# A selective scan on one core: where B is split and spread, where y is summed, and how softplus is capped

**Profiler page.** One profiled execution on the slowest core, in us unless ns is written; L12 is line 12 of the kernel. 1 busy time (PEld: TensorE's weight loads), 2 busy tenths in 40 slices (PEclk: granted clock), 3 DMA queues, 4 the chain that ended last, 5 costly groups with the idle time before them and its releaser, 6 DMA issues. The chain is left out here.

```text
span 22202.6 us, 274668 instructions
## 1 busy us (share of the span) xinstructions
PE 19030.7 (86%) x79688; PEld 9345.4 (42%) x79688; DVE 18284.8 (82%) x22051; ACT 11845.6 (53%) x24441; POOL 14382.1 (65%) x6459
## 2 busy tenths in 40 slices
PE   3999999989878888888888888888888888888877
PEld 2666666656543333333333333333333333333355
DVE  6777777764789999997888888899899888888866
ACT  1333333322127777775666665666666566666633
POOL 1222222212119999997888888999999888888822
PEclk9999999989989899898888888888899888888899
DMA  5000000016662222224444343333233344443477
GB/s 117 25 25 27 27 27 27 27 48 195 178 153 78 71 79 78 79 75 85 89 85 92 79 95 86 85 95 97 82 95 96 80 90 91 83 92 79 86 205 208
DMA packets 1862678, 1946.47 MB, mean 88 GB/s; under 512 B 1378876, under 2 KB 1700478, under 8 KB 1811072
## 3 DMA queue, kind: packets, MB, share of 16 engines
q1 hardware_dynamic: 1836800, 1819.19, 34.3%
q0 software_dynamic: 24576, 113.27, 1.3%
HBM read 1412.67 MB, written 519.64 MB: 87 GB/s over the span
## 5 line engine op out<-in xcount | busy, mean ns | idle before, releaser
L1576 PE MATMUL ybank<-prod,ident 128*128 128x384 f32 x18432 | 8168.9, 580 | 769.3 <-DVE yt L1863 760.2
L1852 DVE TENSOR_TENSOR_SCAN state<-decay,carry,drive_b 128x1154 f32<-128x1154 f32 x3072 | 8036.6, 2616 | 596.2 <-DVE drive_b L1835 574.2
L1809 POOL TENSOR_TENSOR prod<-state,cb 128x1152 f32<-128x1152 f32 x3072 | 7642.8, 2494 | 1363.9 <-DVE state L1852 1315.2
L1576 PEld LDWEIGHTS ybank<-prod,ident 128*128 128x128 f32 x18432 | 3652.0, 215 | 5367.5 <-issue 2474.4
L1661 ACT ACTIVATE decay<-delta,a_neg 128x384 f32<-128x384 f32 x9216 | 4962.0, 603 | 32.1 <-POOL delta L1779 24.6
L1835 DVE TENSOR_TENSOR drive_b<-du,bbank 128x1155 f32<-128x1155 f32 x3072 | 4195.7, 1366 | 791.9 <-PE bbank L1567 165.6
L1567 PE MATMUL bbank<-crow,sel 16*128 16x384 f32 x6144 | 2997.9, 569 | 580.2 <-DVE drive_b L1835 550.3
L1671 ACT ACTIVATE du<-carry 128x2 f32<-128x2 f32 x3072 | 631.2, 205 | 3711.3 <-DVE drive_b L1835 3652.5
L343 POOL TENSOR_TENSOR a_centred<-a_xin,a_mean 96x3072 f32<-96x3072 f32 x48 | 322.4, 6717 | 3454.0 <-DMA a_xin<-x 3454.0
L1567 PEld LDWEIGHTS bbank<-crow,sel 16*128 16x128 f32 x6144 | 968.6, 197 | 2027.2 <-DVE drive_b L1835 1314.4
L1557 PE MATMUL pbank<-dts,dtw 25*128 25x384 f32 x2304 | 1141.0, 577 | 708.2 <-ACT relu L1626 683.6
(11 more groups left out here) (159 smaller groups left out, 25018.0 us busy)
## 6 DMA issues: line engine op xcount, KB each, us to landing
cb<-c_rows SPq DMA_DIRECT2D x768, 768.0 KB, 7.8
u<-xc SPq DMA_DIRECT2D x96, 2304.0 KB, 18.8
ysum<-yt SPq DMA_DIRECT2D x96, 2304.0 KB, 10.8
yt<-ysum SPq DMA_DIRECT2D x72, 2304.0 KB, 21.5
c_rows<-xf SPq DMA_DIRECT2D x144, 480.0 KB, 12.9
s_xt<-x SPq DMA_DIRECT2D x12, 4608.0 KB, 28.9
a_xin<-x SPq DMA_DIRECT2D x48, 1152.0 KB, 7.2
x<-a_xin SPq DMA_DIRECT2D x48, 1152.0 KB, 5.6
```

What stands on the lines that cost most here:

```text
L1576: mm = pe.matmul(ybank[:, j, 0:LINE], ident[:, :], prod[n % 4][:, j, :], start=n == 0, stop=n == N - 1)
L1809: pool.tensor_tensor(prod[n % 4][:, :, :], state[n % 4][:, :, 0:LINE], cb[q % 2][:, n:n + 1, :].broadcast_to([128, NJ, LINE]), ALU.mult).t ...
L1852: sc = dve.tensor_tensor_scan(out=h, data0=a, data1=d, initial=carry[:, n, first:first + 1], op0=ALU.mult, op1=ALU.add)
```

**Old kernel.**

- time, median of 3 runs: 22209.75 us (22198.17 to 22250.03)
- the profiled execution: its time, its span: 22204.52 us, 22202.6 us
- busy share of the span: PE, DVE, POOL, ACT: 86%, 82%, 65%, 53%
- mean granted TensorE clock: 0.903 of full speed
- stretch 11000 to 13000 us: DVE, POOL, PE, ACT busy: 1753.01, 1757.95, 1712.36, 1278.46 us of 2000
- stretch 17000 to 19000 us: DVE, POOL, PE, ACT busy: 1730.81, 1739.96, 1692.91, 1268.84 us of 2000

**Reference program.**

```
delta = jax.nn.softplus(delta + delta_bias[None, :, :, None])
def step(h, inp):
    d, ut, bt, ct = inp
    h = jnp.exp(d[..., None] * A) * h + (d * ut)[..., None] * bt[:, :, None, :]
    y = jnp.einsum('bkdn,bkn->bkd', h, ct)
    return (h, y)
_, ys = jax.lax.scan(step, h0, (dl, ul, bl, cl))
return jnp.moveaxis(ys, 0, -1) + D[None, :, :, None] * u
```

**Change tried.**

- B: ScalarE writes B's rows as bf16 (part 0), GpSimd takes the rest, ScalarE writes that as bf16 (part 1), and GpSimd takes what remains (part 2). Three transfers stack the parts on 48 partitions (`b3`), and `spread_b` becomes one bf16 product over 48 rows in place of a float32 product over 16.
- y: TensorE loads `yt` into `ybank` with an identity product (`put_y`) ahead of the 8 products, and ScalarE copies the finished bank back to `yt`. The three additions on VectorE are gone.
- Softplus: min(t, 1/64) on GpSimd (`soft_low`) becomes two ScalarE operations, a relu of |x| - log 64 (`soft_cap`) and an exponential of its negative less log 64. `relu` no longer has a tile of its own but is written into `delta`. Some operations stand at other tiles.

```diff
+                    act.wait_ge(crow_ready, s + 1)
+                    act.activation(parts[q % 2][:, 0, :], crow[q % 2][0:B * N, :], ACT.Copy).then_inc(b_high, 1)
+
+                def middle(it, q):
+                    act.wait_ge(b_rest, at(it, q) + 1)
+                    act.activation(parts[q % 2][:, 1, :], rest[:, :], ACT.Copy).then_inc(b_mid, 1)
...
+                def b_residue(it, q):
+
+                    pool.wait_ge(b_high, at(it, q) + 1)
+                    if later(at(it, q)):
+                        pool.wait_ge(b_low, at(it, q))
+                    pool.tensor_tensor(rest[:, :], crow[q % 2][0:B * N, :], parts[q % 2][:, 0, :],
+                                       ALU.subtract).then_inc(b_rest, 1)
+
+                def b_last(it, q):
+                    pool.wait_ge(b_mid, at(it, q) + 1)
+                    pool.tensor_tensor(parts[q % 2][:, 2, :], rest[:, :], parts[q % 2][:, 1, :],
+                                       ALU.subtract).then_inc(b_low, 1)
...
+                def b_stack(it, q):
+
+                    s = at(it, q)
+                    wait(b_low, s + 1)
+                    for t in range(3):
+                        sp.dma_start(b3[q % 4][t * B * N:(t + 1) * B * N, :], parts[q % 2][:, t, :]).then_inc(b_in[q % 4], 16)
...
                     if n == 0:
-                        pe.wait_ge(crow_ready, at(it, q) + 1)
+                        pe.wait_ge(b_in[q % 4], b_loads(it, q))
...
                     pe.matmul(bbank[:, 0:LINE], sel[:, n].rearrange("r b d -> r (b d)"),
-                              crow[q % 4][0:B * N, :], start=True, stop=True).then_inc(b_ready, 1)
+                              b3[q % 4][:, :], start=True, stop=True).then_inc(b_ready, 1)
+
+                def put_y(it, q):
+
+                    i = q // SUBS % 2
+                    if q % SUBS == 0:
+                        pe.wait_ge(y_in[i], tiles(it + 1))
+                    for j in range(NJ):
+                        pe.wait_ge(y_done, at(it, q) * NJ + j + 1)
+                        pe.matmul(ybank[:, j, 0:LINE], ident[:, :], lines(yt[i], j, col, first_line(q)),
+                                  start=True, stop=False)
...
+                        if n == 2:
+                            put_y(it, q)
                         if n >= 2:
                             add_up(it, q, n - 2)
...
+                def soft_cap(it, q):
+
+                    act.wait_ge(dt_taken, (at(it, q) + 1) * NJ)
+                    if later(at(it, q)):
+                        act.wait_ge(delta_ready, at(it, q))
+                    act.activation(low[:, :, :], tail[:, :, :], ACT.Relu, bias=consts[:, 3:4]).then_inc(low_set, 1)
...
+                def soft_low(it, q):
+
+                    act.wait_ge(low_set, at(it, q) + 1)
+                    act.activation(low[:, :, :], low[:, :, :], ACT.Exp, scale=-1.0,
+                                   bias=consts[:, 3:4]).then_inc(low_ready, 1)
...
+                def take_y(it, q, j):
+                    i = q // SUBS % 2
+                    if j == 0:
+                        act.wait_ge(acc_done, (at(it, q) + 1) * N + 4)
+                    act.activation(lines(yt[i], j, col, first_line(q)),
+                                   ybank[:, j, 0:LINE].rearrange("p (l a b) -> p l a b", l=2, b=WS),
+                                   ACT.Copy).then_inc(y_done, 1)
...
+                        if before and n == TAKE:
+                            for j in range(NJ):
+                                take_y(*before, j)
                         if n < N - 2:
                             decays(it, q, n + 2)
                         elif one:
...
-                    pool.tensor_scalar(low[:, :, :], tail[:, :, :], SPLIT, None, ALU.min).then_inc(low_ready, 1)
...
-                def take_y(it, q, j):
-                    i = q // SUBS % 2
-                    if j == 0:
-                        if q % SUBS == 0:
-                            dve.wait_ge(y_in[i], tiles(it + 1))
-                        dve.wait_ge(acc_done, (at(it, q) + 1) * N + 4)
-                    v = lines(yt[i], j, col, first_line(q))
-                    dve.tensor_tensor(v, ybank[:, j, 0:LINE].rearrange("p (l a b) -> p l a b", l=2, b=WS),
-                                      v, ALU.add).then_inc(y_done, 1)
```

More of the change, by code:

```diff
@@ L60 @@
 SPLIT = 1 / 64
+LOG_SPLIT = 4.1588830833596715
 C0, C1, C2 = 0.9999999708, -0.49996632, 0.327558
@@ L1306, in scan_phase @@
         cb = [sb(f"cb{i}", [128, N, LINE]) for i in range(2)]
-        crow = [sb(f"crow{i}", [2 * B * N, LINE]) for i in range(4)]
+        crow = [sb(f"crow{i}", [2 * B * N, LINE]) for i in range(2)]
         delta = [sb(f"delta{i}", [128, NJ, LINE]) for i in range(2)]
@@ L1313, in scan_phase @@
         ln_one = sb("ln_one", [128, 2])
-        consts = sb("consts", [128, 3])
-        relu = sb("relu", [128, NJ, LINE])
+        consts = sb("consts", [128, 4])
+        parts = [sb(f"parts{i}", [B * N, 3, LINE], BF16) for i in range(2)]
+        b3 = [sb(f"b3_{i}", [3 * B * N, LINE], BF16) for i in range(4)]
+        rest = sb("rest", [B * N, LINE])
         dts = sb("dts", [XR + 1, LINE])
@@ L1322, in scan_phase @@
         a_neg = sb("a_neg", [128, K * NJ, N])
+        a_exp = sb("a_exp", [128, K * NJ, N])
         ds_t = sb("ds_t", [128, K * NJ])
@@ L1347, in _ @@
                                    base=0, pattern=[[-1, 128]], channel_multiplier=1).then_inc(w_set, 1)
-                pool.affine_select(out=sel[:, :, :, :], in_=sel[:, :, :, :], compare_op=ALU.not_equal,
-                                   fill=1.0, base=0, pattern=[[-1, N], [-N, B], [0, DD]],
-                                   channel_multiplier=1).then_inc(w_set, 1)
+                done = 1
+                for part in range(3):
+                    pool.wait_ge(w_set, done)
+                    pool.affine_select(out=sel[:, :, :, :], in_=sel[:, :, :, :], compare_op=ALU.not_equal,
+                                       fill=1.0, base=-B * N * part,
+                                       pattern=[[-1, N], [-N, B], [0, DD]],
+                                       channel_multiplier=1).then_inc(w_set, 1)
+                    done += 1
             @block.sync
@@ L1368, in _ @@
                                      dt_projs_b.rearrange("(o k) (j p) -> o (k j) p", o=1, p=DD)).then_inc(w_in, 16)
-                        sp.dma_start(a_neg[rows, :, :],
+                        sp.dma_start(a_exp[rows, :, :],
                                      A_logs.rearrange("k (j p) n -> p (k j) n", p=DD)).then_inc(w_in, 16)
@@ L1423, in scan_phase @@
         sp_waited = sem("sp_waited")
-        pool_waited = sem("pool_waited")
+        low_set = sem("low_set")
         u_in = [sem(f"u_in{i}") for i in range(2)]
@@ L1427, in scan_phase @@
         y_out = [sem(f"y_out{i}") for i in range(2)]
-        xp_done, dt_ready = map(sem, ("xp_done", "dt_ready"))
+        xp_done, dt_ready, b_high, b_rest, b_mid, b_low = map(
+            sem, ("xp_done", "dt_ready", "b_high", "b_rest", "b_mid", "b_low"))
+        b_in = [sem(f"b_in{i}") for i in range(4)]
         dt_done, dt_taken, soft_ready, delta_ready, du_ready = map(
@@ L1458, in c_loads, with b_loads @@
                 return ((it + turn * NPAIR) * SUBS + q // 2) * (16 * B)
+            def b_loads(it, q):
+                return ((it + turn * NPAIR) * (QS // 4) + q // 4) * 48 + 48
             def part(t, c):
@@ L1517, in chunk_end @@
                             sp.dma_start(yt[i][:, :, :, :], part(ysum, after)).then_inc(y_in[i], 16)
-                c_spread(0, 0)
-                c_spread(0, 1)
+                for q in range(2):
+                    c_spread(0, q)
+                    b_stack(0, q)
                 def step(it, q, last, before):
@@ L1527, in step @@
                         c_spread(*two)
+                        b_stack(*two)
                 pairs(sp, step)
@@ L1573, in add_up @@
                     for j in range(NJ):
-                        if n == 0:
-                            pe.wait_ge(y_done, at(it, q) * NJ + j + 1)
                         mm = pe.matmul(ybank[:, j, 0:LINE], ident[:, :], prod[n % 4][:, j, :],
-                                       start=n == 0, stop=n == N - 1)
+                                       start=False, stop=n == N - 1)
                     mm.then_inc(acc_done, 1)
@@ L1614, in front @@
                     s = at(it, q)
-                    if later(s, 4):
-                        act.wait_ge(c_written, s * 16 - 48)
-                    act.activation(crow[q % 4][:, :], pbank[0:2 * B * N, 0:LINE], ACT.Copy).then_inc(crow_ready, 1)
+                    if later(s, 2):
+                        act.wait_ge(c_written, s * 16 - 16)
+                        act.wait_ge(b_in[(q - 2) % 4], b_loads(it, q - 2) if q >= 2 else b_loads(it - 1, q + QS - 2))
+                    act.activation(crow[q % 2][:, :], pbank[0:2 * B * N, 0:LINE], ACT.Copy).then_inc(crow_ready, 1)
```

(66 more changed lines are left out.)

12 lines of the change are left out of this document (6 added, 6 removed).

**Outcome.** Run time went down by 1.6%.

| | before | after |
|---|---|---|
| time, median | 22210.81 us (4 runs, 22198.17 to 22250.03) | 21864.62 us (4 runs, 21848.02 to 21887.7) |
| ratio, 95% interval | | 0.9842 (0.9825 to 0.9859) |
| span of the profiled execution | 22202.6 us | 21849.1 us |
| mean granted TensorE clock | 0.903 | 0.918 |

The change makes the kernel faster by 346 us, or 1.6%. The forecast was 21370 us.

A forecast was written before the change was run, and what follows sets the result against it. VectorE's loop was taken to set the scan's pace. A step of 38.1 us less 3.1 plus 0.9 gives 35.9 us; 384 steps at 2.2 us save 840 us, so 21370 us, range 21050 to 21850 us.

The forecast's parts named there:

- a tile which nothing disturbs takes 4.38 us: VectorE's loop in the scan: 4.38 us from one drive to the next, so 8 tiles take 35.0 us.
- the 3.1 us a step above 8 such tiles: VectorE's scan step: mostly y's additions (2.1 us) and idle time ahead (0.9 us); removing all 3.1 us saves 1190 us.
- The charge of 0.9 us a step: Scan step: 0.9 us added back for late TensorE spreads, fuller ScalarE tiles and GpSimd close to its limit.
- the loads of y: TensorE at tile 2: three added products, read like those of the input projection, costing 3.8 us a step.
- the bf16 spreads: TensorE: eight float32 spreads of 7.8 us a step become single bf16 passes of perhaps a quarter of that.
- The reason given, a low clock: TensorE after the new products at tile 2: the next spread expected late where the clock is low; no separate size.
- the way to the other side: VectorE's loop: ScalarE's 4.8 us lands wholly there through late starts; step grows 1.7 us, to 22860 us; slower 0.07.
- The sign: Whole kernel: expected faster, chance 0.89; the same 0.04, slower 0.07.
- the first term: Scan steps: 384 x 3.1 = 1190 us saved if nothing else rose.

**Why the prediction was wrong.**

**The main cause of the measured gain.** The kernel became faster by 346 us, mainly because TensorE's queue at tile 1 got shorter, and not because the additions left VectorE. With the three additions put back on VectorE and the rest of the change kept, the kernel took 21933.69 us, 302 us below the kernel before (22235.88 us beside it; 278 us by the scans' starts in the two traces). With y's move alone it took 22133.49 us, 102 us below. In the kernel before, TensorE did at tile 1 a float32 spread of B (0.91 us at full clock), an input projection (1.56 us in columns) and the last sum into the bank (2.20 us), 4.67 us in a tile of 4.38 us, and VectorE's first addition waited for the bank. With the bf16 spread of 0.33 us that sum is 4.09 us. The time that VectorE lost from scan 1 to scan 2, summed over the program, fell from 459 to 238 us with B's parts and the new softplus, and from 459 to 231 us with B's parts alone, with the additions still there both times.

Neither B's parts nor the new softplus gives the time alone: B's parts alone gained 90 us and the softplus alone cost 182 us, but together they gained 302 us. With B's parts alone 142 us arose at the gap into the next step, where ScalarE waits for GpSimd's delta before it takes TensorE's next step-size products. With the new softplus ScalarE waits there for an earlier operation of GpSimd instead, and with both parts neither that wait nor the 142 us are left; that the one is the cause of the other is argued. The softplus alone left TensorE later at tile 1 in a column direction, at a granted clock of 0.60 for 0.83 in the tile ahead of it: the last sum began 4.0 us after scan 1, for 3.3 us in the kernel before. With the shorter spread beside it the clock there is 0.70, but the sum begins after 2.4 us. Why the clock falls there was not isolated.

**That a tile which nothing disturbs takes 4.38 us was right.** It is 4.38 us after the change too.

**That the 3.1 us a step above 8 such tiles are mostly what the change takes away was the step that failed.** This term was 384 x 3.1 = 1190 us, and it was put down to the three additions (2.1 us a step) and the wait ahead of them (0.9 us). In the very stretch from which it was read, 11000 to 19000 us of the kernel before, the time above undisturbed tiles is 647 us or 3.1 us a step, but only 401 us or 1.9 us a step stand at the two gaps with the additions (from scan 1 to 2 and from 2 to 3). 77 us are stalls where the loop branches back, 116 us are the two changes of direction in the stretch, and 53 us are spread over the other tiles. The additions with their wait are 643.5 us on VectorE there; they cost less than that because VectorE stands idle in an undisturbed tile too, between drive and scan, and part of an addition falls into that time:

```profile
15004.57 1.37 DVE L1835 TENSOR_TENSOR drive_b<-du,bbank 128x1155 f32<-128x1155 f32 x1
15006.20 2.62 DVE L1852 TENSOR_TENSOR_SCAN state<-decay,carry,drive_b 128x1154 f32<-128x1154 f32 x1 [0.26 <-DVE drive_b L1835]
```

The scan phase of the kernel before, from its first scan to its last, has 1124 us above undisturbed tiles (3068 gaps of 4.372 us). Of these, 188 us are gaps between the four directions and 125 us are stalls where the loop branches back, and no part of the change acts on either to shorten it; they grew by 48 and 40 us. What could be gained was 1124 - 188 - 125 = 811 us.

**The charge of 0.9 us a step for late spreads and a fuller ScalarE was close in size.** It was 384 x 0.9 = 346 us; outside the loop back and the changes of direction the kernel after has 538 - 165 = 373 us of excess left. The charge was not added up from rows, so that is partly luck. (Of its parts, the loads of y took 3.4 us a step for 3.8 us, and the bf16 spreads 595.6/217 = 2.7 us, a third of the float32 ones and not a quarter.) The place was right: the new products at tile 2 stand ahead of the next spread. In the timeline of the kernel after, a column step:

```profile
11123.20 2.29 ACT L1746 ACTIVATE yt<-ybank 128x384 f32<-128x384 f32 x3 [0.58 <-PE ybank L1609]
11123.36 1.56 PE L1569 MATMUL pbank<-u,xpw 128*56 128x384 f32 x2
...
11124.85 4.38 PE L1602 MATMUL ybank<-yt,ident 128*128 128x384 f32 x6
...
11129.05 2.12 PE L1609 MATMUL ybank<-prod,ident 128*128 128x384 f32 x6
...
11131.10 0.33 PE L1592 MATMUL bbank<-b,sel 48*128 48x384 bf16 x1
...
11131.47 1.37 DVE L1927 TENSOR_TENSOR drive_b<-du,bbank 128x1155 f32<-128x1155 f32 x1 [1.90 <-PE bbank L1592]
```

The loads of y take 4.38 us, the spread behind them comes at 11131.10, and the drive waits 1.90 us. The reason given, a low clock, was not the main one in the column directions. The operand is read at a stride of 8 words in the column directions: with it read in row order the excess from scan 3 to scan 4, summed over each column direction, went from 134 and 133 us to 2 and 2 us, and the kernel took 21733.5 us. The Trainium skill says in "SBUF — State Buffer", section "Door 1: The DMA port swizzle (why `[64,N]` ≈ `[32,N]`)", that on-chip memory is read in lines of 16 bytes and that each access that crosses to a new line pays; the trace agrees, with a median of 0.87 us for one of these matmul instructions in column order against 0.49 us in row order. In the first direction 47 and 61 us stand at the gaps from scan 1 to 2 and from 3 to 4, and only in the first step of each chunk, the one with the three start sums together at tile 0. The stretch that the prediction read did not hold that direction, and it was not in the sum.

**That ScalarE's added work would land wholly in VectorE's loop, through late starts, was the way to the other side, and it did not come.** ScalarE's wait for drives fell from 9.9 to 6.2 us a step and was not used up. Apart from the first step of each direction, late starts show in one place: in the 24 first steps of a chunk in the first direction the drive of tile 2 waits for them, 50.6 us in all.

**The sum.** What could be gained was 811 us, less 373 us left, 40 us more at the loop back and 48 us more between directions: 350 us against 346 us measured. The prediction had 1190 - 346 = 840 us. The sign was right, the size was 2.4 times too large. Of the 494 us too much, 379 are the first term (1190 for 811), 88 the loop back and the changes of direction, which got longer and had no term, and 27 the charge.

**What to carry to other kernels.**

Split the time of a step that lies above its undisturbed tiles by where it arises (tile, loop back, change of direction) over the whole phase before calling it gain; a stretch that mixes directions gives a wrong mean and hides time that no edit touches. When work leaves the busiest engine, look at the queue that takes it: three products put ahead of a short one that feeds the loop took back 332 - 7 = 325 us, from scan 3 to scan 4, of the 238 + 238 - 47 = 429 us that the additions' leaving gave from scan 1 to scan 3 (the kernel after against the one with the additions put back). Parts of a change can be worth little or less than nothing alone and still carry it together, so test them both ways, alone and left out.

**What the hardware showed that was not expected.**

- Where its loop branches back, VectorE loses 0.6 us (first column direction) or 2.8 us (second) with contiguous chunk transfers. With the chunks in 256-byte packets it loses 3.7 and 11.2 us on average in the kernel after and up to 5.5 us in the kernel before. Why the two kernels differ was not tested. The Trainium skill says in "Runtime: NRT & Kernel Launch", section "Instruction fetch mechanics", that a taken branch to a target outside the engine's instruction window forces a fetch by DMA before execution goes on. The stalls and the four instruction packets among 17198 fit that; no run here shows the fetch as the cause.
- In the kernels with B's parts the gaps into the second and fourth direction are 83 and 84 us where they were 63 us. With contiguous chunks they are 62 us. Ahead of these two directions TensorE waits 29.8 and 30.4 us for the 12 KB transfers that stack B's parts, with contiguous chunks 14.7 and 14.6 us, so half of that wait goes with the 256-byte packets of the first chunks. Of the kernel after, from 11000 to 19000 us:

```profile
PE bbank L1592 <- DMA b<-parts: 46.5, 2, 30.4
```

- Column order costs every engine that reads or writes it: an addition on VectorE 0.85 against 0.55 us, a copy on ScalarE 0.90 against 0.48 us, a product on GpSimd 1.19 against 1.00 us, a float32 matmul instruction on TensorE 0.87 against 0.49 us (medians, 384 positions).
